# A two-layer decoder on one core: mask conversions, bias parts, value sums and late keys in other places

## The chip, the cores and the metric

The kernel runs on one core of a Trainium2 chip. The metric is device microseconds of one execution. The engines are TensorE (PE, with its weight loads shown as PEld), VectorE (DVE), ScalarE (ACT), GpSimd (POOL) and SyncE (SP), whose queue starts all transfers here.

## The reference

`x` is 4 x 512 x 128, the context 4 x 77 x 128, with 16 heads of 8. Six residual stages, each on `ln(x)`, a layer norm without weights:

```python
x = x + alibi_attention(ln(x))            # softmax(q k/sqrt(8) - slope|i-j|, causal) v, then Wo
x = x + cross_attention(ln(x), ctx, mask) # scores = -inf where mask == 0
x = x + experts(ln(x))                    # 1 shared + 8 routed, top 2
x = x + late_attention(ln(x))             # softmax over all keys, then the causal mask: no renormalising
x = x + slots(ln(x), ctx)                 # 3 rounds of slot attention and a GRU, x's rows as slots
x = x + quantised_ffn(ln(x))              # block floating point, 3 mantissa bits
```

The projections carry biases: `bv`, `bo` of both attentions, `b_fc`, `b_proj`, the router's `rb`, together 1160 numbers.

## The kernel before, in words

The five engines run programs of their own, written out by hand and tied by counting semaphores (`then_inc`, `wait_ge`). Float32 products are made from float16 halves (`xTh`, `xTl`, `wh`, `wl`), a bias from three bfloat16 parts in `bias3`, multiplied by a row of ones.

**Setup.** SP issues all input transfers. VectorE clears buffers, takes statistics of all of `x` (`statistics`, L772), and ends them in `layer_norms`; GpSimd splits the first weights (`split(0)`, L390 and L392) once the constants have landed, then raises the variances to -0.5 (`root_variances`, L408, one instruction for each of the 4 batches), then converts both copies of the mask from int32 to 0 or -60000 in float16 (L468, L470). The three bias parts are cut on 3 partitions of a row that lies in `probs`: ScalarE copies to bfloat16 (L526), VectorE subtracts (L1183), twice. VectorE normalises a batch in four instructions (`normalised`, L799); TensorE transposes, and projects queries, keys and values (L1222, L1208).

**Attention.** Each of the three attentions runs over 16 groups (4 batches of 512 tokens, 4 groups of 4 heads). A group: TensorE selects the group's queries and keys into `sel_bank` (`select_q`, `select_k`); ScalarE takes the queries out (`take_q`), VectorE the keys (`take_k`, into `Kf`); GpSimd spreads the keys into one copy per head (`keys_alone`, L420, the head copy); TensorE makes the scores for the maxima into the two banks of `ring_bank` (`maxima`, L1343) and VectorE reduces them (L876); the scores again, into `pair_bank` (L1376); ScalarE's exponentials (L610) into `probs`; TensorE adds up values and denominators by key tile into `sum_bank` (`sum_values`, L1425, float32, four heads side by side); ScalarE takes them out (`take_sums`), TensorE turns them (`turn_sums`), VectorE divides (`normalise`). TensorE's order for a group is `step`, four pieces j = 0 to 3, each with a chunk of the next group's maxima between the scores and the sums of the piece before.

In the late attention the denominator takes every key, the numerator only the causal ones. So the sums of one key tile are three parts: `only_sum` over earlier and own queries, `Vzero` over `diag`, a masked copy that GpSimd makes (L446), and `Vone` over the rest. `sum_values(b, i, s, first, last)` issues some of these parts; the fourth maximum of a chunk stands behind the first part:

```python
for s in due:
    sum_values(pb, pi, s, last=1)
    if has_max and s == due[0]:
        maxima(mb, mi, mj, first=3)
    sum_values(pb, pi, s, first=1)
```

Only the late chunks have a fourth maximum (`MAX_CHUNK`: 3, 1 and 4 units).

Of the kernel before, what the change touches and what calls it, by code (L numbers as in the profile page):

```python
# [23 lines left out]
P = 128  # L24
B, S, D = 4, 512, 128
# [22 lines left out]
R_SECOND, R_THIRD, R_ALL = R_COLS, R_COLS + 1, R_COLS + 2  # L48
# [160 lines left out]
def decoder(nc, w_split, w_down, w_slots, w_quant, vecs, rows, x_in, ctx_in, pen_in, penT_in,  # L209
            k16, k32, kj, out, phases=PHASES):  # L210
    base = plan()
    with ExitStack() as ctx:
# [27 lines left out]
        bias3, ones3 = sb("bias3", [P, R_COLS], BF16), sb("ones3", [P, P], BF16)  # L240
        c16 = sb("c16", [P, K_COLS], F16)
# [22 lines left out]
        row = probs[0:3, 3:5, :].rearrange("p a b -> p (a b)")[:, 0:R_ALL]  # L264
        row_part = probs[0:3, 5, :].bitcast(BF16)[:, 0:R_COLS]
# [12 lines left out]
        penTi = probs[0:C, 0:2, :].bitcast(I32).rearrange("p a (b c) -> p (a b) c", b=2)  # L278
# [40 lines left out]
        names = """x_in c_in k_in m_in out_done row_part row_left ready_split up_high ready_pen ln_step xn_ready a_ready a_free high  # L319
# [8 lines left out]
        loaded = [sem(f"loaded{i}") for i in range(7)]  # L328

# [28 lines left out]
        def _(sp):  # L358
            for b in range(B):
                sp.dma_start(x[:, b], x_in[:, b]).then_inc(sm["x_in"], 16)  # L360
            sp.dma_start(stage[:, 0:W_CROSS], w_split[:, 0:W_CROSS]).then_inc(loaded[0], 16)
            for dst, src in ((id32, k32[:, 0:P]), (seen, k32[:, P:2 * P]), (qconst, k32[:, 2 * P:]),
                             (vec, vecs), (row, rows), (c16, k16)):
                sp.dma_start(dst if dst is row else dst[:], src).then_inc(sm["c_in"], 16)
# [17 lines left out]
        def _(pool):  # L382
# [27 lines left out]
            def stage_values(ph):  # L410
# [14 lines left out]
                def step(b, i, select=True):  # L425
# [29 lines left out]
                with pool.Fori(0, B - 1) as b:  # L455
                    for i in range(NG):
                        step(b, i)
# [3 lines left out]
            pool.wait_ge(sm["c_in"], 96)  # L461
# [50 lines left out]
        def _(act):  # L512
# [8 lines left out]
            act.wait_ge(sm["c_in"], 96)  # L521
            act.wait_ge(sm["buffers_set"], SET_UP)
# [40 lines left out]
            def attention(ph):  # L563
# [55 lines left out]

                def step(b, i, select, first=False):  # L620
# [7 lines left out]
                if ph == "alibi":  # L628

                    act.wait_ge(sm["ready_pen"], 2)  # L630
# [114 lines left out]
        def _(dve):  # L745
# [17 lines left out]
            dve.wait_ge(sm["x_in"], 16 * B)  # L763
# [3 lines left out]
            def statistics(prev, b):  # L767

                if prev is not None:
# [43 lines left out]
            def attention(ph):  # L813
# [366 lines left out]
            dve.wait_ge(sm["c_in"], 96)  # L1180
            for n, later in enumerate((R_SECOND, R_THIRD)):
                dve.wait_ge(sm["row_part"], n + 1)
                nc.vector.scalar_tensor_tensor(out=row[:, 0:R_COLS], in0=row_part, scalar=row[:, later:later + 1],  # L1183
                                               in1=row[:, 0:R_COLS], op0=ALU.mult, op1=ALU.add)\
                    .then_inc(sm["row_left"], 1)
# [12 lines left out]
        def _(pe):  # L1198
            pe.sem_inc(sm["pv_done"], PV_CREDIT)
            pe.wait_ge(sm["buffers_set"], SET_UP)  # L1200
            pe.wait_ge(sm["c_in"], 96)

            pe.wait_ge(sm["row_part"], 3)
# [58 lines left out]
            def attention(ph):  # L1262
# [8 lines left out]
                if ph == "cross":  # L1271
                    c0 = f["ctx"]
                    pe.wait_ge(sm["ready_pen"], 2)
# [165 lines left out]
                def step(b, i, first=False, left=NG):  # L1439
# [4 lines left out]
                    for j in range(4):  # L1444
# [251 lines left out]
def lay_out(i):  # L1696
# [4 lines left out]
    for e in range(EXPERTS):  # L1701
# [15 lines left out]
                           g["L1_ffn_b_fc"], g["L1_ffn_b_proj"], g["L0_ffn_rb"]])[None].repeat(3, axis=0)  # L1717
    rows = np.concatenate([rows, -np.tri(3, 2, -1, rows.dtype)], axis=1)
# [56 lines left out]
```

## Time and profile before

| | |
|---|---|
| time, median of 3 runs | 1043.99 us (1043.58 to 1044.49) |
| profiled execution, its own time | 1047.95 us |
| its span, first to last instruction | 1046.1 us |
| busy: PE, DVE, ACT, POOL | 868.1, 719.0, 508.9, 336.9 us |
| busy PE, 0 to 49 us (setup and alibi projections) | 17.31 us |
| busy PE, 606 to 836 us (late groups) | 221.63 us |

A busy time adds up the instructions of one engine; idle time of an engine costs only where another waits for it. The profiled execution is one, and a little above the median.

### The profile page before, as it was taken

What the parts mean: (1) busy time and instruction counts of PE and PEld (TensorE: products, weight loads), DVE (VectorE), ACT (ScalarE), POOL (GpSimd) and SP (SyncE); (2) the same over time, 40 slices, a digit from 0 to 9 for tenths busy, and PEclk for the clock granted to TensorE, in tenths of its full rate; (3) what the DMA queues carried; (4) which work ended last, traced back from release to release, by engine and by line L of the source; (5) the groups of instructions that cost most, each with busy time, mean ns of one, the idle gap of its engine ahead of it and who ended that gap; (6) DMA issues with size and microseconds to landing.
All of it is one profiled execution on the core that took longest, in us unless ns stands there. A gap on an engine that the chain in (4) does not pass through costs nothing.

```text
span 1046.1 us, 19251 instructions
## 1 busy us (share of the span) xinstructions
PE 868.1 (83%) x7045; PEld 437.4 (42%) x7045; DVE 719.0 (69%) x1532; ACT 508.9 (49%) x680; POOL 336.9 (32%) x343
## 2 busy tenths in 40 slices
PE   1689999985788868999987799999999949789445
PEld 0345555553444434666554233333333324334223
DVE  7777777747444456888884877777777555653875
ACT  2235655652344434545463255555556636567223
POOL 5422342321222340000001255665665521121223
PEclk9999999997799997999996899999999969899867
DMA  9000000000000000000000000000000000000001
GB/s 307 30 1 2 2 1 0 1 2 1 2 1 1 1 1 1 1 1 1 0 0 0 1 2 2 1 1 1 0 0 1 3 0 1 0 0 0 0 1 41
DMA packets 3411, 10.68 MB, mean 10 GB/s; under 512 B 633, under 2 KB 1145, under 8 KB 3017
## 3 DMA queue, kind: packets, MB, share of 16 engines
q1 hardware_dynamic: 3350, 9.84, 2.8%
q8 instruction: 42, 0.69, 0.3%
q14 instruction: 19, 0.16, 0.0%
HBM read 8.79 MB, written 1.05 MB: 9 GB/s over the span
## 4 chain that ended last, share of the span: by engine, by line
PE 62%; DVE 15%; issue 10%; ACT 6%; POOL 5%; DMA 0%; DVEq 0%; POOLq 0%; SPq 0%; ACTq 0%
PE pair_bank L1208 12%; PE sum_bank L1425 11%; PE ring_bank L1343 8%; PE pair_bank L1376 7%; PE sum_bank L1208 5%; PE sel_bank L1208 4%; PE ring_bank L1208 3%; DVE O L799 3%; DVE Mneg L876 3%; PE ring_bank L1436 2%; POOL diag L446 2%; ACT probs L610 2%; DVE stats L772 1%; PE pair_bank L1383 1%; POOL probs L486 1%
## 5 line engine op out<-in xcount | busy, mean ns | idle before, releaser
L876 DVE TENSOR_REDUCE Mneg<-ring_bank 128x1 f16<-128x512 f32 (+3 forms) x576 | 315.2, 577 | 106.5 <-PE ring_bank L1343 40.5
L610 ACT ACTIVATE probs<-pair_bank 128x1024 f32<-128x1024 f32 (+2 forms) x256 | 238.1, 968 | 144.2 <-PE pair_bank L1376 66.2
L420 POOL TENSOR_TENSOR probs<-Kf,c 128x2048 f16<-128x2048 f16 (+1 forms) x32 | 68.8, 2152 | 200.8 <-DVE Kf L844 120.4
L446 POOL TENSOR_TENSOR diag<-probs,seen 128x256 f32<-128x256 f32 x128 | 92.9, 731 | 87.8 <-ACT probs L610 87.1
L1343 PE MATMUL ring_bank<-stage,Qr 128*128 128x512 f16 x256 | 101.4, 398 | 9.8 <-DVE Mneg L876 7.3
L1343 PE MATMUL ring_bank<-probs,Qr 128*128 128x77 f16 (+4 forms) x512 | 98.1, 254 | 7.7 <-DVE Mneg L876 3.6
L408 POOL TENSOR_TENSOR rstd<-rstd,half 128x4 f32<-128x4 f32 x24 | 26.2, 1127 | 229.7 <-DVE rstd L790 229.6
L1425 PE MATMUL sum_bank<-probs,Vone 128*9 128x128 f32 (+4 forms) x1024 | 89.5, 433 | 11.2 <-ACT probs L610 10.7
L1376 PE MATMUL pair_bank<-Qf,stage 128*128 128x512 f16 x256 | 76.2, 383 | 0.0
L662 ACT ACTIVATE probs<-pair_bank 128x512 f32<-128x512 f32 x72 | 42.7, 594 | 67.3 <-PE pair_bank L1208 67.3
L1376 PE MATMUL pair_bank<-Qf,probs 128*128 128x512 f16 (+4 forms) x320 | 74.5, 320 | 1.0 <-ACT probs L610 1.0
L420 POOL TENSOR_TENSOR stage<-Kf,c 128x2048 f16<-128x2048 f16 x16 | 57.6, 3600 | 35.5 <-DVE Kf L847 35.5
L1208 PE MATMUL sum_bank<-stage,probs 128*128 128x128 f16 (+1 forms) x896 | 59.4, 224 | 6.8 <-DVE x L997 6.8
L1017 DVE TENSOR_TENSOR probs<-probs,pair_bank 128x512 f32<-128x512 f32 x72 | 49.0, 683 | 21.0 <-ACT probs L662 20.8
L1343 PEld LDWEIGHTS ring_bank<-probs,Qr 128*128 128x128 f16 x512 | 46.8, 100 | 36.3 <-DVE Mneg L876 12.9
L1208 PEld LDWEIGHTS sum_bank<-stage,probs 128*128 128x128 f16 (+1 forms) x896 | 54.2, 100 | 18.5 <-issue 8.3
L1343 PEld LDWEIGHTS ring_bank<-stage,Qr 128*128 128x128 f16 x256 | 24.8, 97 | 87.5 <-DVE Mneg L876 51.7
L893 DVE RECIPROCAL rden<-ring_bank 128x16 f32<-128x16 f32 x48 | 12.4, 258 | 66.3 <-PE ring_bank L1436 66.3
L1208 PE MATMUL pair_bank<-Qh,wh 128*128 (+1 forms) x144 | 55.8, 388 | 0.1
L1208 PE MATMUL pair_bank<-Ql,wh 128*128 (+1 forms) x144 | 55.7, 387 | 0.0
L1208 PE MATMUL pair_bank<-Qh,wl 128*128 (+1 forms) x144 | 55.6, 386 | 0.0
L586 ACT ACTIVATE Qr<-sel_bank,zero_vec 128x512 f16<-128x512 f32 x32 | 22.0, 687 | 62.5 <-PE sel_bank L1208 62.5
(264 smaller groups left out, 1679.8 us busy)
## 6 DMA issues: line engine op xcount, KB each, us to landing
stage<-w_split_dram SPq DMA_DIRECT2D x1, 2304.0 KB, 16.4
w<-w_down_dram SPq DMA_DIRECT2D x1, 1152.0 KB, 18.7
x<-x_in_dram SPq DMA_DIRECT2D x4, 256.0 KB, 3.9
out_dram<-x SPq DMA_DIRECT2D x4, 256.0 KB, 2.2
c<-k_dram SPq DMA_DIRECT2D x1, 641.0 KB
diag<-pen_in_dram SPq DMA_DIRECT2D x1, 616.0 KB
probs<-penT_in_dram SPq DMA_DIRECT2D x1, 616.0 KB
we<-w_slots_dram SPq DMA_DIRECT2D x1, 576.0 KB, 19.6
```

The costliest lines, as they stand in the source:

```text
L408: nc.gpsimd.tensor_tensor(rstd[:, r], rstd[:, r], half[:, r], ALU.pow).then_inc(sm["rstd_done"], 1)
L420: nc.gpsimd.tensor_tensor(alone[ph][:, i, :, 0:kw], Kf[:, i % 2, 0:kw].unsqueeze(1).to_broadcast([P, GH, kw]), c16[:, K_HEAD:K_HEAD + GH]. ...
L446: nc.gpsimd.tensor_tensor(diag[:, u], probs[:, u].rearrange("p (r c) -> p r c", r=2)[:, :, k * P:(k + 1) * P], seen[:].unsqueeze(1).to_bro ...
L610: nc.scalar.activation(probs[:parts, slot].rearrange("p (a b) -> p a b", a=2)[:, :, 0:width], pair[:, :, 0:width], ACT.Exp, scale=SCALE).t ...
L662: nc.scalar.activation(silu[:, n % 2, :], pair_bank[:, (f["pair"] + n) % 2, 0], ACT.Silu).then_inc(sm["silu_done"], 1)
L799: nc.vector.tensor_scalar(xn[:, b, t, :], x[:, b, t, :], mean[:, n:n + 1], rstd[:, n:n + 1], ALU.subtract, ALU.mult).then_inc(sm["xn_ready ...
L876: last_part = nc.vector.tensor_reduce(Mneg[:, i % 2, t:t + tiles, 32 * g + M_ROW], bank[:, c:c + tiles * w].rearrange("p (t k) -> p t k", ...
L1017: nc.vector.tensor_tensor(hid[:, e % 3, n % 2, :], silu[:, n % 2, :], pair_bank[:, (f["pair"] + n) % 2, 1], ALU.mult) .then_inc(sm["s_free ...
L1208: last = nc.tensor.matmul(dst, lhsT, rhs, start=(n == 0), stop=(n == len(pairs) - 1))
L1343: last = nc.tensor.matmul(dst, Qr[:, i, t * P:(t + 1) * P], alone[ph][:, i, g, 0:w], start=True, stop=(ph != "cross"))
L1376: last = nc.tensor.matmul(dst[:, c:c + S - q0], alone[ph][:, i, g, k * P:k * P + m], Qf[:, i, q0:S], start=True, stop=(ph != "cross"))
L1425: mm = nc.tensor.matmul(sum_bank[32 * g:32 * g + DH + 1, q0:q1], w, pr, start=(s == 0 and e == 0), stop=True, skip_group_check=True)
```

## The change

Five edits. (1) The mask conversions leave the setup: GpSimd converts a quarter (one batch of one copy) behind the head copy of groups 1 and 2 of each batch of the alibi attention, whose GpSimd loop is written out for that; the int32 copy lies in the place of `w3`, whose load therefore waits until all eight are done; ScalarE no longer waits for the masks. (2) The bias rows come as 116 x 10, are cut in three by five VectorE instructions, and each part goes to one partition of `bias3` by a transfer from `bias_cut`. (3) The statistics of a batch wait for that batch of `x` alone. (4) The late value sums of a key tile are issued in one run, with the fourth maximum behind them. (5) In the cross and late groups ScalarE takes the keys out, behind `take_sums`; the first two groups of each attention stay on VectorE.

```diff
+        bias_in = sb("bias_in", [BIAS_ROWS, R_COLS // BIAS_ROWS])
+        bias_cut = sb("bias_cut", [BIAS_ROWS, 3, R_COLS // BIAS_ROWS], BF16)
...
-        penTi = probs[0:C, 0:2, :].bitcast(I32).rearrange("p a (b c) -> p (a b) c", b=2)
+        penTi = w3[0:C].bitcast(I32).rearrange("p e h d -> p (e h d)")[:, 0:B * S].rearrange("p (b s) -> p b s", b=B)
...
+            sp.dma_start(bias_in[:], rows).then_inc(sm["row_in"], 16)
             for b in range(B):
-                sp.dma_start(x[:, b], x_in[:, b]).then_inc(sm["x_in"], 16)
+                sp.dma_start(x[:, b], x_in[:, b]).then_inc(x_loaded[b], 16)
...
+            sp.wait_ge(sm["row_cut"], 5)
+            for n in range(3):
+                sp.dma_start(bias3[n:n + 1], bias_cut[:, n]).then_inc(sm["row_part"], 16)
...
-            sp.dma_start(w3[:], w_down).then_inc(loaded[4], 16)
...
+            sp.wait_ge(sm["ready_pen"], 2 * B)
+            sp.dma_start(w3[:], w_down).then_inc(loaded[4], 16)
...
                         if ph == "cross":
                             split_up(b, i)
+                        elif i in (1, 2):
+
+                            dst, src = (penT, penTi) if i == 1 else (pen, peni)
+                            nc.gpsimd.tensor_scalar(dst[:, b], src[:, b], 0, MASKED, ALU.is_equal, ALU.mult)\
+                                .then_inc(sm["ready_pen"], 1)
                         return
...
-                    nc.gpsimd.tensor_scalar(penT[:], penTi, 0, MASKED, ALU.is_equal, ALU.mult)\
-                        .then_inc(sm["ready_pen"], 1)
-                    nc.gpsimd.tensor_scalar(pen[:], peni, 0, MASKED, ALU.is_equal, ALU.mult)\
-                        .then_inc(sm["ready_pen"], 1)
...
-            for n in range(3):
-                if n:
-                    act.wait_ge(sm["row_left"], n)
-                nc.scalar.activation(bias3[0:3] if n == 2 else row_part, row[:, 0:R_COLS], ACT.Identity)\
-                    .then_inc(sm["row_part"], 1)
...
+                def take_k(b, i):
+
+                    act.wait_ge(sm["ksel_ready"], f["group"] + b * NG + i + 1)
+                    nc.scalar.activation(Kf[:, i % 2, 0:kw], sel_bank[:, 0:kw], ACT.Identity,
+                                         bias=qconst[:, NG:NG + 1]).then_inc(sm["kf_done"], 1)
...
                             take_sums(b + (i - 1) // NG, (i - 1) % NG)
+                        if j == 0 and select and ph != "alibi":
+                            take_k(b + (i + 2) // NG, (i + 2) % NG)
...
-                    act.wait_ge(sm["ready_pen"], 2)
...
-            dve.wait_ge(sm["x_in"], 16 * B)
+            dve.wait_ge(sm["row_in"], 16)
+            for n in range(3):
+                if n:
+
+                    dve.wait_ge(sm["row_cut"], 2 * n - 1)
+                    nc.vector.tensor_tensor(bias_in[:], bias_in[:], bias_cut[:, n - 1], ALU.subtract)\
+                        .then_inc(sm["row_cut"], 1)
+                    dve.wait_ge(sm["row_cut"], 2 * n)
+                nc.vector.tensor_copy(bias_cut[:, n], bias_in[:]).then_inc(sm["row_cut"], 1)
...
-                        if j == 1 and left > 1:
+                        if j == 1 and left > 1 and ph == "alibi":
                             take_k(b2, i2)
...
-            pe.wait_ge(sm["row_part"], 3)
+            pe.wait_ge(sm["row_part"], 48)
...
-                        due = [] if first and j == 0 else list(stages_of(ph, (j - 1) % 4))
-                        for s in due:
-                            sum_values(pb, pi, s, last=1)
-                            if has_max and s == due[0]:
-                                maxima(mb, mi, mj, first=3)
-                            sum_values(pb, pi, s, first=1)
-                        if has_max and not due:
+                        for s in ([] if first and j == 0 else stages_of(ph, (j - 1) % 4)):
+                            sum_values(pb, pi, s)
+                        if has_max:
                             maxima(mb, mi, mj, first=3)
```

TensorE, late attention, the second and third piece of a group, before (`ring_bank<-stage,Qr` is a maximum matmul, `pair_bank` the scores, `sum_bank` the sums):

```order
L1343 MATMUL ring_bank<-stage,Qr 128x512
L1425 MATMUL sum_bank<-probs,only_sum 9x256 x4
L1343 MATMUL ring_bank<-stage,Qr 128x512
L1425 MATMUL sum_bank<-diag,Vzero 9x128 x4
L1425 MATMUL sum_bank<-probs,Vone 9x256 x4
L1343 MATMUL ring_bank<-stage,Qr 128x512
L1376 MATMUL pair_bank<-Qf,stage 128x512 x2
```

and the same place of the changed kernel:

```order
L1360 MATMUL ring_bank<-stage,Qr 128x512
L1442 MATMUL sum_bank<-probs,only_sum 9x256 x4
L1442 MATMUL sum_bank<-diag,Vzero 9x128 x4
L1442 MATMUL sum_bank<-probs,Vone 9x256 x4
L1360 MATMUL ring_bank<-stage,Qr 128x512 x2
L1393 MATMUL pair_bank<-Qf,stage 128x512 x2
```

The fourth maximum moved behind the two other parts of the sums, next to the first maximum of the following piece.

ScalarE, late attention, one group before (`probs` are the exponentials, `Qr` the queries of a later group):

```order
L586 ACTIVATE Qr<-sel_bank,zero_vec 128x512
L610 ACTIVATE probs<-pair_bank 128x1024 x2
L618 ACTIVATE sums<-sum_bank 128x512
L610 ACTIVATE probs<-pair_bank 128x1024 x6
L586 ACTIVATE Qr<-sel_bank,zero_vec 128x512
```

and of the changed kernel:

```order
L592 ACTIVATE Qr<-sel_bank,zero_vec 128x512
L616 ACTIVATE probs<-pair_bank 128x1024 x2
L624 ACTIVATE sums<-sum_bank 128x512
L631 ACTIVATE Kf<-sel_bank,qconst 128x512
L616 ACTIVATE probs<-pair_bank 128x1024 x6
```

The keys (`Kf`) came in between the sums and the third exponential; GpSimd's head copy waits for them.

## Rows read from the trace of the kernel before

**Rows 1.** Busy us (x instructions) by engine in the late groups' stretch:

```profile
core 0: us, PE busy (x) PEld busy (x) DVE busy (x) ACT busy (x) POOL busy (x), PEclk, DMA share, GB/s
606.00:836.00 230.00, 221.63 (x1975) 81.11 (x1979) 173.44 (x291) 134.66 (x150) 144.62 (x165) 1.00 0.00 1
```

**Rows 2.** Timeline of DVE, setup: start us, us, instruction [idle before, ended by]:

```profile
6.87 3.19 DVE L772 BATCH_NORM_STATS2 stats<-x 128x6 f32<-128x128 f32 x16 [3.30 <-DMA x<-x_in_dram]
...
14.78 1.41 DVE L1183 SCALAR_TENSOR_TENSOR probs<-probs 3x1160 f32<-3x1160 bf16 x1 [1.24 <-ACT probs L526]
16.12 2.13 DVE L799 TENSOR_SCALAR O<-x,mean,rstd 128x128 f32<-128x128 f32 x8
...
20.03 10.81 DVE L799 TENSOR_SCALAR O<-x,mean,rstd 128x128 f32<-128x128 f32 x4
...
31.36 1.10 DVE L799 TENSOR_SCALAR O<-x,mean,rstd 128x128 f32<-128x128 f32 x4
```

**Rows 3.** Timeline of POOL, setup:

```profile
10.29 0.66 POOL L390 CAST wh<-stage 128x512 f16<-128x512 f32 x1 [9.46 <-DMA c<-k_dram]
...
12.29 5.87 POOL L408 TENSOR_TENSOR rstd<-rstd,half 128x4 f32<-128x4 f32 x4
19.23 7.10 POOL L468 TENSOR_SCALAR penT<-probs 77x2048 f16<-77x2048 int32 x1 [1.07 <-DMA probs<-penT_in_dram]
26.32 4.38 POOL L470 TENSOR_SCALAR pen<-diag 128x1232 f16<-128x1232 int32 x1
40.80 3.60 POOL L420 TENSOR_TENSOR probs<-Kf,c 128x2048 f16<-128x2048 f16 x1 [10.10 <-DVE Kf L844]
```

**Rows 4.** Timeline of PE, setup:

```profile
17.60 1.94 PE L1222 MATMUL ring_bank<-id,O 128*128 128x128 f32 x8 [17.60 <-DVE O L799]
...
31.58 0.59 PE L1208 MATMUL ring_bank<-xTh,wh 128*128 128x512 f16 x1 [9.88 <-DVE xTl L808]
```

**Rows 5.** The page's DMA queue of SP: packets, MB, share of 16 engines' span:

```profile
q1 hardware_dynamic: 3350, 9.84, 2.8%
```

**Rows 6.** Timeline of DVE, start of the cross stage:

```profile
247.38 2.15 DVE L799 TENSOR_SCALAR O<-x,mean,rstd 128x128 f32<-128x128 f32 x8 [1.15 <-POOL rstd L408]
```

**Rows 7.** Timeline of POOL and DVE in one alibi group:

```profile
108.11 1.77 DVE L876 TENSOR_REDUCE Mneg<-ring_bank 128x1 f16<-128x384 f32 x4
108.28 3.60 POOL L420 TENSOR_TENSOR probs<-Kf,c 128x2048 f16<-128x2048 f16 x1 [7.33 <-DVE Kf L844]
```

**Rows 8.** Timeline of ACT in one cross group, its first exponential:

```profile
303.59 1.02 ACT L610 ACTIVATE probs<-pair_bank 77x1024 f32<-77x1024 f32 x1 [1.31 <-PE pair_bank L1383]
```

**Rows 9.** Chain of waits, late group: start us, share us, what:

```profile
682.61 0.98 PE sum_bank L1425 x8
683.59 0.32 PE ring_bank L1343
683.91 0.34 PE sum_bank L1425 x8
...
685.23 0.68 DVE Mneg L876
...
690.41 0.61 PE sum_bank L1425 x8
...
692.86 0.22 PE ring_bank L1343
...
698.07 0.98 PE sum_bank L1425 x8
```

**Rows 10.** Timeline of ACT, DVE and POOL, same late group:

```profile
680.71 0.69 ACT L586 ACTIVATE Qr<-sel_bank,zero_vec 128x512 f16<-128x512 f32 x1 [1.25 <-PE sel_bank L1208]
...
684.32 0.60 ACT L618 ACTIVATE sums<-sum_bank 128x512 f32<-128x512 f32 x1 [0.94 <-PE sum_bank L1425]
...
684.56 0.74 DVE L847 TENSOR_SCALAR Kf<-sel_bank,qconst 128x512 f16<-128x512 f32 x1
...
685.38 3.60 POOL L420 TENSOR_TENSOR stage<-Kf,c 128x2048 f16<-128x2048 f16 x1 [1.19 <-DVE Kf L847]
...
688.94 2.24 POOL L446 TENSOR_TENSOR diag<-probs,seen 128x256 f32<-128x256 f32 x3
```

More of the change, by code:

```diff
@@ L47 @@
 R_BV0, R_BO0, R_BV1, R_BO1, R_FC, R_PROJ, R_RB, R_COLS = 0, 128, 256, 384, 512, 1024, 1152, 1160
-R_SECOND, R_THIRD, R_ALL = R_COLS, R_COLS + 1, R_COLS + 2
+BIAS_ROWS = 116
 K_ID, K_QH, K_QL, K_KH, K_KL, K_MASK, K_MASKT, K_HEAD, K_COLS = 0, 128, 640, 1152, 1664, 2176, 2432, 2560, 2564
@@ L262, in decoder @@
             ("cross", probs[:, 6:10].bitcast(F16).rearrange("p a b -> p (a b)")), ("late", stage[:, 0:4096].bitcast(F16)))}
-        row = probs[0:3, 3:5, :].rearrange("p a b -> p (a b)")[:, 0:R_ALL]
-        row_part = probs[0:3, 5, :].bitcast(BF16)[:, 0:R_COLS]
         diag = sb("diag", [P, 8, 2, P])
@@ L317, in decoder @@
         amax, magics = sb("amax", [P, 64]), sb("magics", [P, 2, 64])
-        names = """x_in c_in k_in m_in out_done row_part row_left ready_split up_high ready_pen ln_step xn_ready a_ready a_free high
+        names = """row_in row_cut c_in k_in m_in out_done row_part ready_split up_high ready_pen ln_step xn_ready a_ready a_free high
             s_ready s_free qsel_ready qr_done ksel_ready kf_done mt_ready qfin_done pv_done sums_taken v_staged alone_done
@@ L328, in decoder @@
         loaded = [sem(f"loaded{i}") for i in range(7)]
+        x_loaded = [sem(f"x_loaded{b}") for b in range(B)]
         def slot_bank(b):
@@ L358, in _ @@
         def _(sp):
+            sp.dma_start(bias_in[:], rows).then_inc(sm["row_in"], 16)
             for b in range(B):
-                sp.dma_start(x[:, b], x_in[:, b]).then_inc(sm["x_in"], 16)
+                sp.dma_start(x[:, b], x_in[:, b]).then_inc(x_loaded[b], 16)
             sp.dma_start(stage[:, 0:W_CROSS], w_split[:, 0:W_CROSS]).then_inc(loaded[0], 16)
-            for dst, src in ((id32, k32[:, 0:P]), (seen, k32[:, P:2 * P]), (qconst, k32[:, 2 * P:]),
-                             (vec, vecs), (row, rows), (c16, k16)):
-                sp.dma_start(dst if dst is row else dst[:], src).then_inc(sm["c_in"], 16)
+            for dst, src in ((id32, k32[:, 0:P]), (seen, k32[:, P:2 * P]), (qconst, k32[:, 2 * P:]), (vec, vecs), (c16, k16)):
+                sp.dma_start(dst[:], src).then_inc(sm["c_in"], 16)
+            sp.wait_ge(sm["row_cut"], 5)
+            for n in range(3):
+                sp.dma_start(bias3[n:n + 1], bias_cut[:, n]).then_inc(sm["row_part"], 16)
             sp.dma_start(keypos[:], kj).then_inc(sm["k_in"], 16)
@@ L454, in stage_values @@
                 pool.wait_ge(sm["a_free"], CREDIT + f["max"])
-                with pool.Fori(0, B - 1) as b:
-                    for i in range(NG):
-                        step(b, i)
+                if ph == "alibi":
+                    for b in range(B - 1):
+                        for i in range(NG):
+                            step(b, i)
+                else:
+                    with pool.Fori(0, B - 1) as b:
+                        for i in range(NG):
+                            step(b, i)
                 for i in range(NG):
                     step(B - 1, i, i < NG - 2)
-            pool.wait_ge(sm["c_in"], 96)
+            pool.wait_ge(sm["c_in"], 80)
             split(0)
@@ L618, in take_sums @@
                     nc.scalar.activation(sums[:], sum_bank[:], ACT.Identity).then_inc(sm["sums_taken"], 1)
+                kw = C if ph == "cross" else S
+                def take_k(b, i):
+                    act.wait_ge(sm["ksel_ready"], f["group"] + b * NG + i + 1)
+                    nc.scalar.activation(Kf[:, i % 2, 0:kw], sel_bank[:, 0:kw], ACT.Identity,
+                                         bias=qconst[:, NG:NG + 1]).then_inc(sm["kf_done"], 1)
                 def step(b, i, select, first=False):
@@ L626, in step @@
                             take_sums(b + (i - 1) // NG, (i - 1) % NG)
-                if ph == "alibi":
-                    act.wait_ge(sm["ready_pen"], 2)
+                        if j == 0 and select and ph != "alibi":
+                            take_k(b + (i + 2) // NG, (i + 2) % NG)
                 for i in range(NG):
@@ L762, in _ @@
             dve.wait_ge(sm["buffers_set"], SET_UP)
-            dve.wait_ge(sm["x_in"], 16 * B)
+            dve.wait_ge(sm["row_in"], 16)
[6 more added lines that the diff above has]
+                nc.vector.tensor_copy(bias_cut[:, n], bias_in[:]).then_inc(sm["row_cut"], 1)
             stats_of = stats[:].rearrange("p (b t) s -> p b t s", b=B)
             def statistics(prev, b):
-                if prev is not None:
+                if prev is None:
+                    dve.wait_ge(x_loaded[b], 16)
+                else:
                     wait_x(dve, prev, b)
@@ L1178, in _ @@
             layer_norms("alibi")
[L1180 to L1185, printed above, removed]
             for ph in mains:
@@ L1200, in _ @@
             pe.wait_ge(sm["buffers_set"], SET_UP)
-            pe.wait_ge(sm["c_in"], 96)
-            pe.wait_ge(sm["row_part"], 3)
+            pe.wait_ge(sm["c_in"], 80)
+            pe.wait_ge(sm["row_part"], 48)
             def products(dst, pairs, done=None):
@@ L1272, in attention @@
                     c0 = f["ctx"]
-                    pe.wait_ge(sm["ready_pen"], 2)
+                    pe.wait_ge(sm["ready_pen"], 2 * B)
                     take_bank(c0)
@@ L1716, in lay_out @@
     rows = np.concatenate([g["L0_attn_bv"], g["L0_attn_bo"], g["L0_xattn_bv"], g["L0_xattn_bo"],
-                           g["L1_ffn_b_fc"], g["L1_ffn_b_proj"], g["L0_ffn_rb"]])[None].repeat(3, axis=0)
-    rows = np.concatenate([rows, -np.tri(3, 2, -1, rows.dtype)], axis=1)
+                           g["L1_ffn_b_fc"], g["L1_ffn_b_proj"], g["L0_ffn_rb"]]).reshape(BIAS_ROWS, R_COLS // BIAS_ROWS)
     mask = g["mask_BxSxS2_ik0"]
```

3 lines of the change are left out of this document (1 added, 2 removed).

## The prediction, made before the changed kernel ran

> **What bounds the kernel now.** I read the table by stretches first, then the timelines of each engine in the first 40 us, then one group of the alibi stage, the cross stage and the late stage, and for the late stage the chain of waits.
>
> In the late stage TensorE is busy 221.63 of 230 us [rows 1]. One group there takes 15.46 us (from 682.61 to 698.07 in the chain of waits, the start of the same sums one group apart, [rows 9]), nearly all of it on TensorE, with one VectorE wait of 0.68 us in it. So anything that takes time from TensorE's own order is worth its price there, until another chain becomes longer.
>
> The first 33 us are another matter: there TensorE mostly waits. Its first transposes start at 17.60 us, its keys matmul only at 31.58 us, after an idle 9.88 us that VectorE ended with a low half [rows 4]. In front of that low half VectorE had four normalisations that took 10.81 us; the next four of the same shape took 1.10 us [rows 2]. The 10.81 us lie exactly beside GpSimd's two mask conversions, 7.10 and 4.38 us from 19.23 to 30.70 us [rows 3]. VectorE stood still for GpSimd there: 9.7 us. Earlier, VectorE began its first normalisations at 16.12 us, behind two additions for the bias parts (the second at 14.78 us) that wait for ScalarE in turn [rows 2], although GpSimd had started the powers that these normalisations need at 12.29 us [rows 3].
>
> **The change, part by part.**
>
> *Mask conversions.* Two long GpSimd instructions leave the setup; eight quarters (77x512, 128x308) go behind the head copies of groups 1 and 2 of each batch in the alibi stage. The setup gains the stall: 10.81 - 1.10 = 9.7 us, on the path, since TensorE's keys matmul waited for just that. In the alibi groups a quarter costs 7.10/4 = 1.8 or 4.38/4 = 1.1 us on GpSimd, which there idles 7.33 us before each head copy [rows 7]. Whether VectorE is held up there too: during the head copy of 3.60 us that began at 108.28 us, four maxima reductions took 1.77 us, 0.44 each, without a gap [rows 7], so GpSimd's work does not stop instructions that read PSUM, and the alibi groups have no others on VectorE. Bounds: 0, and 11.5 us if all eight were to stop VectorE as they did in the setup. I take 0. ScalarE's wait for the masks ahead of its first exponential goes too; GpSimd had ended them at 30.70 us, well ahead, so 0. The GpSimd wait for the mask transfers stays; they come later by three more issues, and were there by 19.23 us, while GpSimd's next work, the head copy at 40.80 us [rows 3], moves only to 28.7 us. No cost unless they are over 9 us late.
>
> *Bias parts.* Three ScalarE copies and two VectorE additions on 3 partitions leave; five VectorE instructions on 116x10 come ahead of the statistics. A 128x128 normalisation takes 2.15/8 = 0.27 us [rows 6], so five cost at most 1.4 us, and VectorE idles 3.30 us there waiting for x [rows 2]: nothing on the path. What remains ahead of the first normalisation is the first power: in the cross stage VectorE started 1.15 us after its own last instruction, as soon as it had one [rows 6]. GpSimd's split of the weights, ahead of the powers, starts when the last constants land, at 10.29 us [rows 3]; one transfer is now issued ahead of x, one fewer behind it, so I move that by up to 0.4 us. Normalisations then start at 12.29 + 1.15 + 0.3 = 13.7 us instead of 16.12: 2.4 us.
>
> *Statistics as x lands.* They end some 1.5 us earlier, but the powers wait for the weight split on GpSimd, which the last constants release, and not for the statistics. 0 (no gain even at its best, because GpSimd is the later one).
>
> *Arrival of the bias parts.* This is the new wait. Three transfers of 116 pieces of 20 bytes each are queued behind the constants, which land at about 10.6 us, and TensorE waits for all three before its first transpose, due at 17.60 - 2.4 = 15.2 us. The queue's packets took 2.8% of 16 engines' 1046.1 us for 3350 packets: 0.14 us each, at 2.9 KB on average [rows 5]. So 348 pieces take from almost nothing (by bytes) to 3.0 us over 16 engines, 48.7 us over one. I take under 4.6 us, off the path, because a piece here carries 1/150 of the bytes of the mean packet.
>
> By the Trainium skill's page "DMA: Bandwidth & Descriptors" (section on why a DMA increments its semaphore by 16), a transfer is spread over the largest number of engines up to 16 that divides its slowest dimension: 116 gives 4 engines. At 0.14 us a piece, 87 pieces in a row would land at 22.8 us, 7.6 us too late, and the sum would be 1032.5 us; the trace before has no such transfer, so it neither agrees nor disagrees.
>
> Setup: 9.7 + 2.4 = **12.1 us**.
>
> *Late value sums in one run.* A float32 run costs 0.98 us for 512 columns and 0.34 for 128 [rows 9]: 1.67 ns a column and 0.13 us to begin. A maximum matmul after float16 work takes 0.22, after a float32 run 0.32. So an interruption of a run costs 0.13 + 0.10 = 0.23 us, and each of the four steps of a group has one. In the step with the float32 transposes behind the sums nothing is saved, since the fourth maximum now interrupts there instead. That leaves 3 x 0.23 = 0.69 us a group on TensorE.
>
> *Late keys on ScalarE.* VectorE loses 0.74 us a group [rows 10]; the reductions behind it come earlier, and TensorE's wait of 0.68 us for them should go. Both together would make the group 15.46 - 0.69 - 0.68 = 14.1 us. But the keys feed GpSimd: head copy 3.60 us, then two masks of 2.24/3 = 0.75 us, and only then the sums of the second key tile [rows 10]. I chain it from the start of the last key tile's sums: one run of 640 columns 1.20, sums out on ScalarE 0.60 (and 0.06 between engines), the add on ScalarE at 0.69 like the query copy of the same shape [rows 10], 0.06, head copy 3.60, two masks 1.49, 0.06: 7.76 us. Before, this stretch took 690.41 - 682.61 = 7.80 us. So it stays, GpSimd becomes its limit, and most of the gain in it is lost. The other stretch, 698.07 - 690.41 = 7.66 us, loses two interruptions: 0.46. Group: 15.0 us. Over some 15 group distances: **7 us**. Bounds: 15 x 1.37 = 20 us if GpSimd is not in the way, and 8 us lost if the add on ScalarE sits behind one more exponential (1.02 us, as in the cross stage, [rows 8]) and nothing else is gained.
>
> *Cross keys on ScalarE.* ScalarE idles 1.31 us before its first exponential [rows 8]; even a 512-column copy (0.69) fits. 0; bounds 0 and 16 x 0.69 = 11 us.
>
> Weights for the second half of the experts load later, in the alibi stage, long before use: 0. Sum: 12.1 + 7 = 19.1 us. The profiled execution took 1047.95 us with a span of 1046.1, 0.4% over the median of 1043.99; taken off the median this gives **1024.9 us**.
>
> **Rivals.**
> - *TensorE alone sets the late stage*: GpSimd keeps up. For it: before, TensorE's own order filled that stretch of 7.80 us too, so GpSimd may have had room that the rows don't show. Against it: the chain of 7.76 us. 13 us more gained, 1012 us. Chance 0.12.
> - *The keys on ScalarE cost what the runs save*: late gain 0 or a small loss. For it: the same chain, with one more ScalarE instruction ahead of the head copy. Against: the sums are out earlier by the interruption. 1044 - 12 = 1032 to 1037 us. Chance 0.14.
> - *The stall moves with the masks* into the alibi groups: 9.7 us given back, 1034.6 us. For it: the same instructions on the same engine. Against: [rows 7]. Chance 0.07.
> - *Four engines carry the bias pieces*, 87 in a row at up to 0.14 us: TensorE starts at up to 22.8 us instead of 15.2, 1032.5 us. Against: 20 bytes are not 2.9 KB. Chance 0.07. (This is the skill's rule above.)
> - *Slower than before: one engine carries all 348 pieces.* At 0.14 us each the last lands at 59 us, TensorE starts 44 us late: 1069 us. It decides from (34.3 - 10.6)/348 = 0.068 us a piece, where the wait has eaten all 19.1 us. Chance 0.04.
>
> **How the numbers follow.** Forecast 0.56, rivals as above. The forecast's own range, 1020 to 1030 us, is a group of 14.7 to 15.3 us and a setup gain of 10 to 13 us. The range reaches down over most of the first rival and up over the second to fourth: 1015 to 1036 us. Against 0.2% of the time, 2 us, about what a measurement of this kernel can tell from no change: slower is the last rival, no change needs two of the others at once (0.04), the rest is faster, 0.92.
>
> **What would show it.** Right: four normalisations of the third batch in about 1.1 us, the keys matmul at about 19.4 us; the eight quarter conversions in GpSimd's idle time with maxima reductions beside them unslowed; a late group of 15.0 us in which TensorE waits about 0.7 us for GpSimd's masks at the second key tile, and none for VectorE at the third maximum of its second step. Wrong: a first transpose later than 16 us with the bias transfer as what it waited for; a late group near 14.1 or 15.5 us; ScalarE's key add starting behind an exponential. The whole would be wrong if the late group does not follow the longer of the two chains.

## The result, and the profile after

The changed kernel took 1027.93 us, median of 4 runs (1026.08 to 1030.32), against 1044.24 us for the kernel before on the same chip (4 runs, 1043.58 to 1047.53): a ratio of 0.9838, with a 95% interval of 0.981 to 0.9865. A second comparison gave 1027.09 us against 1044.76 (0.9833, 0.9809 to 0.9858). So it is 16 to 18 us faster, where 19.1 were forecast. The profiled execution took 1030.32 us with a span of 1028.4.

The setup after, timelines of VectorE, GpSimd, ScalarE and TensorE (they answer to [rows 2, 3 and 4]):

```profile
14.58 2.14 DVE L822 TENSOR_SCALAR O<-x,mean,rstd 128x128 f32<-128x128 f32 x8 [5.16 <-POOL rstd L415]
...
19.72 1.10 DVE L822 TENSOR_SCALAR O<-x,mean,rstd 128x128 f32<-128x128 f32 x4
...
11.73 0.61 POOL L397 CAST wh<-stage 128x512 f16<-128x512 f32 x1 [10.89 <-DMA c<-k_dram]
...
30.46 3.60 POOL L427 TENSOR_TENSOR probs<-Kf,c 128x2048 f16<-128x2048 f16 x1 [12.88 <-DVE Kf L867]
...
17.12 1.28 ACT L528 ACT_TABLE_LOAD   x1 [17.12 <-PE ring_bank L1239]
...
15.95 1.94 PE L1239 MATMUL ring_bank<-id,O 128*128 128x128 f32 x8 [15.95 <-DVE O L822]
...
19.95 0.58 PE L1225 MATMUL ring_bank<-xTh,wh 128*128 128x512 f16 x1 [2.06 <-DVE xTl L831]
...
21.57 0.59 PE L1225 MATMUL ring_bank<-xTh,wh 128*128 128x512 f16 x1 [0.19 <-DVE xTl L831]
```

The stall is gone: the third batch's normalisations take 1.10 us (10.81 before), the keys matmul starts at 21.57 us (31.58), the first head copy at 30.46 (40.80). A row that nobody expected is ScalarE's load of its function table, 1.28 us at 17.12, between TensorE's transposes and the first high half; TensorE waits 2.06 us ahead of its queries matmul (0.72 in the kernel before). There the load stood at 3.67 us, ahead of ScalarE's first instruction, which cut the bias parts and has left with them:

```profile
3.67 1.28 ACT L526 ACT_TABLE_LOAD   x1 [3.67 <-DVE eps_vec L757]
```

An alibi group after, GpSimd and VectorE (answers to [rows 7]):

```profile
111.22 3.60 POOL L427 TENSOR_TENSOR probs<-Kf,c 128x2048 f16<-128x2048 f16 x1 [7.29 <-DVE Kf L867]
114.79 1.93 POOL L448 TENSOR_SCALAR penT<-w 77x512 f16<-77x512 int32 x1
...
122.34 3.60 POOL L427 TENSOR_TENSOR probs<-Kf,c 128x2048 f16<-128x2048 f16 x1 [5.39 <-DVE Kf L867]
125.91 1.26 POOL L448 TENSOR_SCALAR pen<-diag 128x308 f16<-128x308 int32 x1
...
114.33 3.09 DVE L899 TENSOR_REDUCE Mneg<-ring_bank 128x1 f16<-128x256 f32 x8
```

The quarters of the masks lie in GpSimd's idle time. Eight reductions beside one of them take 3.09 us, 3.10 in the kernel before, and a group takes 11.12 us (111.22 to 122.34) as before.

A late group after (timelines; answers to [rows 9 and 10]):

```profile
653.78 1.05 PE L1442 MATMUL sum_bank<-probs,only_sum 128*9 128x512 f32 x8
...
655.11 0.60 ACT L624 ACTIVATE sums<-sum_bank 128x512 f32<-128x512 f32 x1 [0.48 <-PE sum_bank L1442]
...
655.61 0.68 ACT L631 ACTIVATE Kf<-sel_bank,qconst 128x512 f16<-128x512 f32 x1
...
656.36 3.60 POOL L427 TENSOR_TENSOR stage<-Kf,c 128x2048 f16<-128x2048 f16 x1 [0.93 <-ACT Kf L631]
...
659.50 0.39 PE L1360 MATMUL ring_bank<-stage,Qr 128*128 128x512 f16 x1 [0.35 <-DVE Mneg L899]
...
659.92 1.41 POOL L458 TENSOR_TENSOR diag<-probs,seen 128x256 f32<-128x256 f32 x2
...
661.39 0.62 PE L1442 MATMUL sum_bank<-probs,only_sum 128*9 128x256 f32 x8 [0.20 <-POOL diag L458]
...
662.59 0.60 PE L1360 MATMUL ring_bank<-stage,Qr 128*128 128x512 f16 x2
...
663.76 0.10 PEld L1360 LDWEIGHTS ring_bank<-stage,Qr 128*128 128x128 f16 x1 [0.63 <-DVE Mneg L899]
...
668.85 1.05 PE L1442 MATMUL sum_bank<-probs,only_sum 128*9 128x512 f32 x8
```

The group takes 15.07 us. Its first stretch, from the run of the last key tile to that of the second, 653.78 to 661.39, takes 7.61 us and is the forecast chain link by link: sums out, key add, head copy, two masks, and TensorE waiting for the masks. The second takes 7.46. TensorE's waits in one group (656.36 to 671.44), in us, with times and the longest:

```profile
PE ring_bank L1360 <- DVE Mneg L899: 0.4, 1, 0.4
PE sum_bank L1442 <- POOL diag L458: 0.2, 1, 0.2
```

So TensorE waits 0.2 us for the masks, where about 0.7 was forecast. It doesn't wait for VectorE at the third maximum of its second step, as forecast, but 0.4 us at the first maximum of the third step (659.50).

A cross group after, ScalarE (answers to [rows 8]):

```profile
271.17 0.33 ACT L631 ACTIVATE Kf<-sel_bank,qconst 128x77 f16<-128x77 f32 x1
272.32 1.02 ACT L616 ACTIVATE probs<-pair_bank 77x1024 f32<-77x1024 f32 x1 [0.82 <-PE pair_bank L1400]
```

The key add takes 0.33 us and leaves 0.82 us idle ahead of the exponential. Cross groups take 6.60 us, as before.

### The profile page after: what moved, and what is told of

The parts are those of the page before. It is cut to its first block, busy times and chain, and to the rows that moved or that the text cites. A ratio compares the mean times of both kernels' runs of the same rounds, so it can differ in the third digit from the quotient of the medians.

```text
span 1028.4 us, 19210 instructions
## 1 busy us (share of the span) xinstructions
PE 853.8 (83%) x7042; PEld 441.5 (43%) x7045; DVE 690.3 (67%) x1507; ACT 515.7 (50%) x705; POOL 335.7 (33%) x349
## 4 chain that ended last, share of the span: by engine, by line
PE 53%; issue 16%; DVE 13%; POOL 10%; ACT 6%; DMA 1%; POOLq 1%; SPq 0%; DVEq 0%; ACTq 0%
PE pair_bank L1225 12%; PE sum_bank L1442 7%; POOL diag L458 6%; PE ring_bank L1360 6%; PE pair_bank L1393 5%; PE sum_bank L1225 5%; PE sel_bank L1225 3%; PE ring_bank L1225 3%; DVE Mneg L899 2%; ACT probs L616 2%; DVE O L822 2%; PE ring_bank L1453 2%; POOL stage L427 1%; PE pair_bank L1400 1%; POOL probs L498 1%
## 5 line engine op out<-in xcount | busy, mean ns | idle before, releaser
L1360 PE MATMUL ring_bank<-stage,Qr 128*128 128x512 f16 x256 | 95.2, 393 | 13.9 <-DVE Mneg L899 8.9
L1040 DVE TENSOR_TENSOR probs<-probs,pair_bank 128x512 f32<-128x512 f32 x72 | 48.9, 683 | 20.9 <-ACT probs L675 20.6
L1360 PEld LDWEIGHTS ring_bank<-stage,Qr 128*128 128x128 f16 x256 | 22.3, 97 | 79.0 <-DVE Mneg L899 61.2
L1364 PE MATMUL ring_bank<-c 128*128 128x128 f16 x256 | 50.8, 225 | 0.0
## 6 DMA issues: line engine op xcount, KB each, us to landing
stage<-w_split_dram SPq DMA_DIRECT2D x1, 2304.0 KB, 16.3
```

The lines of the kernel that those rows point to most:

```text
L1040: nc.vector.tensor_tensor(hid[:, e % 3, n % 2, :], silu[:, n % 2, :], pair_bank[:, (f["pair"] + n) % 2, 1], ALU.mult) .then_inc(sm["s_free ...
L1360: last = nc.tensor.matmul(dst, Qr[:, i, t * P:(t + 1) * P], alone[ph][:, i, g, 0:w], start=True, stop=(ph != "cross"))
L1364: last = nc.tensor.matmul(dst[:, t * P:w], ident16, c16[:, K_MASK:K_MASK + w - t * P], start=False, stop=True, skip_group_check=True)
```

## The experiments

The first eight runs are timed against 7 to 19 runs of the kernel before, median 1044.69 us (first four) or 1045.70 (next four).

### Late sums in one run, alone

```diff
-    sum_values(pb, pi, s, last=1)
-    if has_max and s == due[0]:
-        maxima(mb, mi, mj, first=3)
-    sum_values(pb, pi, s, first=1)
+    sum_values(pb, pi, s)
```

> The kernel before with the late value sums in one run and nothing else changed. Theory A (in the late stage two chains meet: TensorE's own order, and the path over the sums out, the key add, the head copy and the masks on GpSimd; the two late edits only pay together): the key add stays on VectorE behind its reductions, so its wait and the head copy's start hardly move, and a late group falls from 15.46 us to 15.3 at most, 2 us in all. Theory B (the edits add up, each worth its own piece of TensorE's time): 0.46 to 0.69 us less a group, 14.8 to 15.0 us, 7 to 10 us in all.

1046.68 us, ratio 1.0015 (0.9997 to 1.0032). Theory A against theory B, though theory A had the group fall a little and it grew by 0.09 us. One group from head copy to head copy in this kernel, and the waits of TensorE in one group, with times and the longest:

```profile
686.13:701.68 15.55, 14.42 (x133) 5.90 (x132) 11.71 (x21) 9.04 (x11) 9.81 (x12) 1.00 0.01 2
```

```profile
PE ring_bank L1343 <- DVE Mneg L876: 0.8, 2, 0.4
```

The same window of the kernel before, and its waits:

```profile
685.38:700.84 15.46, 15.01 (x134) 5.50 (x132) 11.92 (x21) 9.04 (x11) 9.84 (x12) 1.00 0.01 2
```

```profile
PE ring_bank L1343 <- DVE Mneg L876: 0.3, 1, 0.3
```

TensorE's busy time (the first figure behind the length) fell by 0.59 us, near the 0.69 forecast; the group did not shorten, since TensorE's waits for VectorE grew from 0.3 to 0.8 us. Behind the run, the fourth maximum stands next to the first of the next step; VectorE gets both late and takes them one after the other.

### Keys on ScalarE, alone

```diff
+    if j == 0 and select and ph != "alibi":
+        take_k(b + (i + 2) // NG, (i + 2) % NG)      # ScalarE, behind take_sums
-    if j == 1 and left > 1:
+    if j == 1 and left > 1 and ph == "alibi":        # VectorE
```

> The kernel before with the late and cross key add on ScalarE and nothing else changed. Theory A: ScalarE adds the keys only behind the copy of the sums, and the sums end late because their run is interrupted; the head copy starts later than before, and a late group takes 15.5 to 15.8 us instead of 15.46 (0 to 5 us slower in all). Theory B (VectorE is relieved of 0.74 us a group and TensorE's wait of 0.68 us for it goes): 14.8 us a group, 10 us faster. The cross groups (6.6 us each) stay by both.

1046.99 us, ratio 1.0007 (0.9986 to 1.0029): theory A. A late group takes 15.65 us (head copies at 684.25 and 699.90):

```profile
689.28 0.62 PE L1435 MATMUL sum_bank<-probs,only_sum 128*9 128x256 f32 x8 [0.67 <-POOL diag L446]
...
696.88 1.05 PE L1435 MATMUL sum_bank<-probs,only_sum 128*9 128x512 f32 x8
...
698.65 0.60 ACT L618 ACTIVATE sums<-sum_bank 128x512 f32<-128x512 f32 x1 [0.94 <-PE sum_bank L1435]
...
699.14 0.68 ACT L625 ACTIVATE Kf<-sel_bank,qconst 128x512 f16<-128x512 f32 x1
...
699.90 3.60 POOL L420 TENSOR_TENSOR stage<-Kf,c 128x2048 f16<-128x2048 f16 x1 [1.39 <-ACT Kf L625]
```

From the run's start to the copy of the sums it is 1.77 us here, 1.33 in the changed kernel, where nothing interrupts the run; the head copy follows later by as much, and TensorE waits 0.67 us for the masks. So each late edit alone costs 0.1 to 0.2 us a group, and both together save 0.39.

### The setup alone

```diff
+    if j == 1 and left > 1:                          # VectorE adds the late and cross keys again
-    if j == 1 and left > 1 and ph == "alibi":
```

The sums and the keys are as in the kernel before, all else as changed.

> The changed kernel without its two late edits: masks in the alibi groups, bias parts on 116 partitions, statistics as x lands. If the setup and the late stage are separate terms: the first head copy near 30.5 us as in the changed kernel (40.8 before), the late group at 15.46 us as before, so some 10 to 11 us under the kernel before. If the late stage had gained through anything of the setup (the place of the arrays, the weight load moved): a late group under 15.4 us.

1034.51 us, ratio 0.9892 (0.9851 to 0.9932). First head copy at 29.76 us, late group 15.46: the two parts are separate terms, 10 us and some 7.

### Keys ahead of the sums on ScalarE

```diff
+    if j == 0 and select and ph != "alibi":
+        take_k(b + (i + 2) // NG, (i + 2) % NG)
     if j == 0 and not first:
         take_sums(b + (i - 1) // NG, (i - 1) % NG)
-    if j == 0 and select and ph != "alibi":
-        take_k(b + (i + 2) // NG, (i + 2) % NG)
```

> The changed kernel with ScalarE's two instructions swapped in the cross and the late groups: the key add ahead of the copy of the sums. Theory A (the path over GpSimd sets a late group, and it begins with the sums): the keys no longer wait for the sums, the head copy starts some 0.9 us earlier (bounded by the masks ahead of it on GpSimd), TensorE's wait for the masks of the second key tile (about 0.5 us) goes, and a late group falls from 15.07 to 14.3 to 14.6 us, 7 to 11 us in all. Theory B (TensorE's own order sets the group): 15.07 us, no change; or slower, if the copy of the sums, 0.7 us later, is what TensorE waits for next.

1022.5 us, ratio 0.9796 (0.9744 to 0.9849). Theory A, less than expected: a group of 14.80 us, not 14.3 to 14.6.

```profile
663.02 0.69 ACT L631 ACTIVATE Kf<-sel_bank,qconst 128x512 f16<-128x512 f32 x1
...
663.90 3.60 POOL L427 TENSOR_TENSOR stage<-Kf,c 128x2048 f16<-128x2048 f16 x1
```

```profile
PE ring_bank L1360 <- DVE Mneg L899: 0.3, 1, 0.3
```

The head copy starts 1.60 us after the run (662.30) instead of 2.58, and the wait for the masks is gone; only the wait for VectorE is left. So TensorE's own order with VectorE's answers takes 14.80 us.

### Masks alone

```diff
-    nc.gpsimd.tensor_scalar(penT[:], penTi, ...)     # setup, whole, and pen
+    elif i in (1, 2):                                # behind the head copy, a quarter each
+        dst, src = (penT, penTi) if i == 1 else (pen, peni)
+        nc.gpsimd.tensor_scalar(dst[:, b], src[:, b], 0, MASKED, ALU.is_equal, ALU.mult)
```

> The kernel before with the mask conversions moved into the alibi groups, and nothing else changed. Theory A (the four normalisations of 10.81 us stood still for GpSimd's two conversions, and that was all of it): they take 1.1 us, and the first head copy comes 9.7 us earlier than in the three executions seen with the old setup (40.8 to 42.0 us), so at 31.1 to 32.3 us; with 30.1 us for the whole new setup, this leaves 1 to 2 us for bias parts and statistics. Theory B (part of the stall was the arrival of the masks or of weights, not the conversions): some of it stays, the head copy comes after 33 us. Late groups as before, 15.46 us.

1034.72 us, ratio 0.9896 (0.9841 to 0.9952). The head copy came at 32.15 us, but the constants had landed late in this execution. Where they land differs by over 2 us between executions of equal setups, so the setup is read from the start of GpSimd's weight split, which they release:

| setup | split starts | first transposes | queries matmul | keys matmul | head copy |
|---|---|---|---|---|---|
| before (3 executions) | 10.29, 10.43, 11.04 | +7.1 to 7.3 | +9.8 to 10.0 | +20.8 to 21.4 | +30.5 to 30.9 |
| masks alone | 11.70 | +7.12 | +9.78 | +11.41 | +20.45 |
| changed (5) | 10.53 to 11.73 | +4.2 | +8.2 | +9.8 | +18.7 to 19.4 |
| table early | 12.37 | +4.22 | +6.95 | +8.57 | +17.52 |

The masks are worth 9.8 us at the keys matmul (a mean of 21.17 to 11.41), and the four normalisations of 10.81 us take 1.11: theory A.

```profile
21.25 1.11 DVE L803 TENSOR_SCALAR O<-x,mean,rstd 128x128 f32<-128x128 f32 x4
```

The other setup edits bring the transposes 2.9 us forward and the queries matmul only 1.56. These figures rest on the traces: by the time, the masks alone (0.9896) and the whole setup (0.9892) can't be told apart.

### The function table early

```diff
+    act.wait_ge(sm["buffers_set"], SET_UP)
+    nc.scalar.activation(warm[:], zero_vec[:, 0:1], ACT.Identity)
     act.wait_ge(sm["c_in"], 80)
```

> The changed kernel with one more ScalarE instruction on 128x1 elements of a buffer of its own, ahead of its wait for the constants. Theory A (ScalarE's load of its function table went onto the path, because the instruction that it used to come ahead of left with the bias parts): the load, 1.28 us at 17.12 us, now lies in the first 5 us, and the first head copy comes 1.2 to 1.4 us earlier, counted from the start of GpSimd's weight split (19.1 us on average in three executions): 17.7 to 18.0 us. Theory B (something else is awaited there too, such as the weight halves or the low half's VectorE turn): less than 0.5 us.

1026.8 us, ratio 0.9818 (0.9768 to 0.9869): by the time alone no verdict over the changed kernel, as its interval (0.981 to 0.9865) overlaps. By the table above the queries matmul comes 1.27 us earlier, the head copy 1.2 to 1.9: theory A.

```profile
0.73 1.28 ACT L535 ACT_TABLE_LOAD   x1 [0.73 <-PEq L1780]
...
17.78 0.60 ACT L529 ACTIVATE xTh<-ring_bank 128x512 f16<-128x512 f32 x1 [13.95 <-PE ring_bank L1242]
```

### Powers ahead of the split

```diff
-    pool.wait_ge(sm["c_in"], 80)
-    split(0)
     for ph in mains:
         root_variances(ph)
+        if ph == "alibi":
+            pool.wait_ge(sm["c_in"], 80)
+            split(0)
```

> The changed kernel with GpSimd's powers for the first stage ahead of its wait for the constants and of the weight split, instead of behind them. Theory A (the statistics, done at 9.3 us, are worth nothing because GpSimd is the later one): the powers start at 9.3 to 9.7 us instead of 12.3 to 13.5, TensorE's first transposes follow the landing of the constants and the first normalisations, at 12 to 13 us instead of 15 to 16, and the kernel gains 2 to 3 us, unless the weight halves, now split behind the powers (done near 15.5 us), come after the first high half. Theory B (the setup follows the landing of weights and constants anyway): the first head copy stays within 0.5 us of 30.1 us.

1027.95 us, ratio 0.9829 (0.978 to 0.9878): no gain. Theory A's condition was wrong:

```profile
9.33 4.05 POOL L415 TENSOR_TENSOR rstd<-rstd,half 128x4 f32<-128x4 f32 x4 [8.49 <-DVE rstd L814]
...
14.03 1.15 POOL L399 TENSOR_TENSOR wl<-stage,wh 128x512 f16<-128x512 f32 x1
...
15.54 1.94 PE L1240 MATMUL ring_bank<-id,O 128*128 128x128 f32 x8 [15.54 <-POOL wl L399]
```

The powers start at 9.33 us, but TensorE waits for the weight halves ahead of its transposes, which don't use them. The first head copy came at 30.49 us, the number of theory B, but TensorE's own wait held the setup and not the landing of the constants. The statistics are worth nothing until that wait is moved too.

### Late head copy behind two masks

```diff
-    if u == 2 and select:
+    if u == 4 and select:
         keys_alone(b2, i2)
```

> The changed kernel with GpSimd's late head copy behind the masks of the second key tile instead of ahead of them. Theory A (TensorE waits for these masks only because the head copy of 3.60 us stands in front of them): the wait goes, and a late group falls towards the 14.80 us of the run with the keys first; it can be held up by the next masks, which now queue behind the head copy: 14.7 to 15.0 us. Theory B (it is the keys' place on ScalarE as such that counts, not GpSimd's order): 15.07 us.

1026.45 us, ratio 0.9804 (0.9753 to 0.9856); a late group of 14.81 us (head copies at 661.21 and 676.02), the same as with the keys first. Theory A: what held TensorE was the head copy in front of the masks. The ratio is 0.0034 below the changed kernel's, or 3.6 us, near the 4 us that 0.26 us in 15 groups would give; but the intervals overlap, so the verdict rests on the group's length.

### Three repairs, and one interruption put back

```diff
+    act: take_k ahead of take_sums; the function table early (both as above)
+    pool: two powers, split(0), two powers
-    pe.wait_ge(sm["row_part"], 48)                   # ahead of the first transposes
+    if ph == "alibi" and b == 0 and what != "keys":
+        pe.wait_ge(*((sm["ready_split"], 1) if what == "queries" else (sm["row_part"], 48)))
```

> The changed kernel with three repairs: the key add ahead of the copy of the sums on ScalarE; the function table loaded early; GpSimd's powers ahead of the weight split (two, then the split, then the other two), with TensorE's waits for the weight halves and the bias parts moved from before its first transposes to where they are used. In the run with the powers first, TensorE's transposes began at 15.54 us, 0.35 us after the end of the weight split: its own wait for the weights, not the powers, held them. Theory A (the terms of the setup are in a row, each is worth its time): first transposes 0.5 to 1.5 us after the constants land, queries matmul some 14 to 16 us instead of 19.95, keys matmul 16 to 17.5 instead of 21.57, so 4 to 5 us in the setup, 4.5 us in the late stage (14.80 us a group): 1017 to 1020 us. Theory B (the bias parts or the landing of the weights then set the setup): the values matmul waits, and the setup gains 2 us or less, 1020 to 1023 us.

1019.24 us (6 runs, 1018.12 to 1021.76), ratio 0.9757 (0.9733 to 0.9782), against 0.9833 (0.9809 to 0.9858) for the changed kernel run beside it: 7.9 us faster than the change. Theory A: head copy at 25.21 us (30.2 on average in the changed setup), late group 14.80.

```profile
11.75 1.09 PE L1241 MATMUL ring_bank<-id,O 128*128 128x128 f32 x4 [11.75 <-DVE O L826]
...
14.75 0.63 PE L1227 MATMUL ring_bank<-xTh,wh 128*128 128x512 f16 x1
...
16.46 0.58 PE L1227 MATMUL ring_bank<-xTh,wh 128*128 128x512 f16 x1 [0.22 <-DVE xTl L835]
```

With the fourth maximum of the second step inside its run again:

> The same, with the fourth maximum of a group's second step back inside the run of the sums, as in the kernel before, in the late stage alone. Theory A (behind the run the fourth maximum comes so late that TensorE waits 0.35 us for VectorE at the next maximum; an interruption costs 0.23 us): the wait goes, the interruption comes back, a late group takes 14.65 to 14.75 us instead of 14.80, 1 to 2 us in all, which only the trace can tell. Theory B (the wait only moves): 14.8 to 15.1 us.

1018.81 us (1014.67 to 1025.32), ratio 0.9761 (0.9725 to 0.9796), a late group of 14.86 us (head copies at 661.33 and 676.19): theory B. TensorE's wait of 0.4 us goes, and its busy time grows from 14.16 to 14.44 us a group: the interruption costs about what the wait did.

> The changed kernel once more, for a ratio on the same chip as the two above: 1026 to 1030 us. By the account of the setup, TensorE's first transposes 4.2 us and the first head copy 18.7 to 19.4 us after the start of GpSimd's weight split, whenever the constants land; late group 15.07 us; where the clock is granted low at the starts of the alibi and cross stages differs from execution to execution.

1027.09 us (1021.86 to 1028.85). Transposes 4.22 us and head copy 19.41 us after the split, late group 15.08: as expected.

## Why the prediction was right, and where its steps were off

The time, 1027.93 us, lies in the forecast's own range and 3.0 us above its number. The two large terms hold with their mechanisms. That the number is so near is luck in part, as some misses cancel: the transposes came earlier than forecast while a table load cost 1.27 us, and of the late group's two stretches one was shorter and one longer. By step:

- *Mask stall, 9.7 us*: 9.8 by the run with the masks alone. Right, and with no price in the alibi groups, so the stall did not move with the masks. The Trainium skill's page "SBUF — State Buffer" (section "SBUF: two separate sides") says that VectorE and GpSimd share one port pair, which a GpSimd instruction, or one of VectorE in a mode that uses both its ports, holds alone to its end, and that VectorE's other ports never wait. The trace agrees for the conversions: of the four normalisations of 10.81 us the first alone took 6.38 and ended at 26.41 us, with the first conversion (26.33), while reductions of PSUM run unslowed beside a conversion. It doesn't agree for every GpSimd instruction: beside the powers eight normalisations took 2.14 us, as in the cross stage (2.15).

```profile
20.03 6.38 DVE L799 TENSOR_SCALAR O<-x,mean,rstd 128x128 f32<-128x128 f32 x1
```

- *Bias parts, 2.4 us*: this step failed in one place. The transposes came 2.9 us forward, but the forecast gave the removed ScalarE copies no other work. The first of them had brought the table load, which went onto the path: 1.27 us by the early-table run, leaving 1.56. The Trainium skill's page "ScalarE: Activation LUTs" (section "What ACT_TABLE_LOAD costs") gives about 1283 ns; the trace shows 1.28 us.
- *Constants up to 0.4 us later*: not separable. The split started at 10.29 to 11.70 us with the old order of transfers, at 10.53 to 11.73 in the five executions of the changed setup, at 12.37 with the table early.
- *Bias parts' arrival hidden*: right. In the setup-alone run TensorE, which waits for all three transfers, transposed from 14.75 us. That excludes 22.8 and 59 us, the rivals with four engines or one at 0.14 us a piece; how many engines carried them isn't shown.
- *Statistics 0*: right, for one more reason than given: GpSimd's powers, and behind them TensorE's wait for the weights.
- *Late group 15.0 us*: 15.07. The first stretch took 7.61 us for 7.76, and the rule of the longer chain held: keys first or head copy later both end the wait for the masks, and the group falls to 14.80. But GpSimd is the longer chain by little: TensorE waited 0.2 us for the masks and not 0.7. The second stretch was mis-sized: 7.20 forecast, 7.46 measured, because two removed interruptions there saved 0.2 us and not 0.46. The price of 0.23 was about right for TensorE's busy time; the missing step is VectorE. The 0.68 us that the forecast meant to gain from it is the length of VectorE's reduction in the chain, where TensorE stood still for only 0.3 us. That wait did go, but others came: 0.4 us at the first maximum of the third step, and the 0.63 us of the weight load at 663.76, as VectorE's two banks come free later. This last wait is read from the rows; no run takes it away alone.
- *Rival "TensorE alone", 14.1 us a group*: not to be had in this order; with GpSimd out of the way it is 14.80.
- *Rival "keys cost what runs save"*: wrong in its sum. Each late edit alone gains nothing, and together they gain 0.39 us a group, because the uninterrupted run ends 0.44 us earlier and the keys hang on its end.
- *Late total 7 us*: about 6. From the second late head copy to the last group's copy of values, 584.53 to 833.16 us before, 573.89 to 816.25 after, it is 6.3; on average over three executions with the late stage as before and four with it as changed it is 6.0. Of that 5.0 lies in the 13 distances between the third and the last head copy, the same to 0.1 us in each of them. The rest is the distance from the second to the third copy, which takes 21.8 to 25.3 us over all 13 executions, at a granted clock of 0.62 to 0.77, and differs by 0.9 us between two of the changed kernel, so how much of the rest is the change's isn't shown.

In all, 11.1 us in the setup (first head copy, 41.3 to 30.2 on average over three and five executions) and 6.0 late make 17.1 of the 19.1 forecast; the two comparisons measured 16.3 and 17.7.

## What to carry to other kernels

When an engine's first instruction is removed, ask what came with it: here a table load moved in front of whatever was first then. An interruption that costs the busy engine time may be feeding another engine; price its removal with the waits of that engine, not by busy time. Two edits on two chains that meet can each be worth nothing alone, so undo each of them separately before calling one of them useless.

## What the runs showed of the hardware

Two executions of the changed kernel, windows over the same stretch at the start of the alibi groups (columns as in [rows 1]), the first profile and then the second:

```profile
43.00:51.00 8.00, 6.86 (x32) 3.11 (x32) 5.43 (x15) 0.55 (x1) 0.00 (x0) 0.50 0.00 0
```

```profile
43.00:51.00 8.00, 6.14 (x46) 3.27 (x46) 6.29 (x16) 2.46 (x3) 0.00 (x0) 1.00 0.00 0
```

The same code was granted 0.50 of the clock (the 1.2 GHz level) in one execution and all of it (2.4 GHz) in the other, in both behind a stretch in which TensorE waited for VectorE (2.6 us in four waits from 30 to 39.5 us, the same in both). The distance from the second to the third alibi head copy takes three values over 13 executions: 17.1 us in eight, 18.7 in three (the profile before among them), 20.9 in two (the first profile after among them). So two single traces can differ by 3.9 us there, with no edit behind it; that is why the account above reads distances within a stage and several executions.

VectorE also holds GpSimd up. In the kernel before, two of GpSimd's four powers lie beside VectorE's additions for the bias parts (12.14 and 14.78 us, [rows 2]):

```profile
12.29 2.13 POOL L408 TENSOR_TENSOR rstd<-rstd,half 128x4 f32<-128x4 f32 x1
...
15.38 1.76 POOL L408 TENSOR_TENSOR rstd<-rstd,half 128x4 f32<-128x4 f32 x1
```

The other two took 1.03 and 1.06 us. The four take 5.87 or 5.88 us in all four executions with these additions, and 4.05 or 4.06 in the seven without them that run the four in a row.
